# First-layer attention in pairs of heads, with two 64-row score matmuls per pair

### What is the reference?

```python
h = jnp.take(W, x, axis=0)                                  # (2, 1024, 256)
xn = _layernorm(h)
qkv = (xn @ qkv_w + qkv_b).reshape(b, n, 3, 16, 16)
q, k, v = jnp.moveaxis(qkv, 2, 0)                           # (2, 16, 1024, 16)
attn = jax.nn.softmax(jnp.einsum('bnhd,bmhd->bhnm', q, k) * 16 ** -0.5, axis=-1)
out = jnp.einsum('bhnm,bmhd->bnhd', attn, v).reshape(b, n, c) @ proj_w + proj_b
h = h + out
# then a feed-forward of width 1024, and the second layer (another attention, a mixture of experts)
```

### Which lines change?

Attention goes by pairs of heads. The stacks of a pair's even head lie in rows 0 to 63, those of its odd head in rows 64 to 127, and each plain score contracts over 64 rows only: the two heads' matmuls stand one behind the other in the program, in different rows of the array and different banks. VectorE reduces both banks in one instruction of 1024 elements with two results. Eight steps go to a pair of heads, over all 1024 queries, 64 steps to a sequence as before. 24 of 128 pairs of plain scores come before the first step and two in each step after, so 52 steps carry plain scores and 12 don't. In each step the order is one pair of plain scores, two transposed scores, the values (four matmuls of 512 columns, two steps late), the other pair, two more transposed scores. Exponentials are 512 columns wide instead of 1024 and the transposed scores use three banks instead of four. The maximum is turned and loaded once for every pair of heads (8 times a sequence, before 4), and the values have one bank instead of two. All eight products for q and k come ahead of the scores as before. GpSimd clears other rows of the stacks, in four equal memsets; its later memsets of the maximum rows go.

```diff
-    SLOTS = 10
+    SLOTS = 8
-    STEPS = TB * TT
-    UNITS = GH * TT * 2
-    US = 4
-    AHEAD = UNITS + 12
+    PU = TT * TB
+    STEPS = TT
+    NST = HP * STEPS
+    LEAD = 8
+    ST_BANKS = (4, 5, 6)
+    PV_BANK = 7
+    PBUF = 4
+    LAG = 2
+    def made(n):
+        return min(HP * PU, PU + LEAD + 2 * n)
+    def values_at(n):
+        hp, kt = n // STEPS, n % STEPS
+        if hp and kt == LAG:
+            return []
+        last = n - LAG
+        return [m for m in ([last - 1, last] if hp and kt == LAG + 1 else [last]) if 0 <= m < NST]
...
 # GpSimd
-                    pool.memset(q_stack[NEG:KR, s0:s1, :].bitcast(I32), 0).then_inc(rows_set, 1)
+                    pool.memset(q_rest, 0).then_inc(rows_set, 1)
...
 # ScalarE
-                            act.activation(p_sb[:, n % 2, 2 * jp:2 * jp + 2, :], ps[:, 2 + 2 * jp:4 + 2 * jp, :],
-                                           ACT.Exp, scale=SCALE).then_inc(p_set, 1)
+                        act.activation(p_sb[:, n % PBUF, i, :], ps[:, ST_BANKS[c % 3], :], ACT.Exp, scale=SCALE).then_inc(p_set, 1)
...
 # VectorE
-                dve.tensor_reduce(mx[:, g % 2, n:n + 1], ps[:, u % (RING if u < AHEAD else 2), :], AX.X,
-                                      ALU.max).then_inc(s_max, 1)
+                    dve.tensor_reduce(mx[:, hp % 2, :, t, kh:kh + 1].rearrange("p a o -> p (a o)"),
+                                      ps[:, 2 * (x_ % 2):2 * (x_ % 2) + 2, :], AX.X, ALU.max).then_inc(ring, 1)
...
 # TensorE
+                def score_pair(a):
...
+                    if x_ >= 2:
+                        pe.wait_ge(ring, b * RING + x_ - 1)
+                    for hh in range(2):
+                        half = slice(64 * hh, 64 * hh + 64)
+                        slot = (2 * hp + hh) % SLOTS
+                        ins = pe.matmul(ps[:, 2 * (x_ % 2) + hh, :], q_stack[half, slot, t * P:(t + 1) * P],
+                                        k_stack[half, slot, kh * BANK:(kh + 1) * BANK], start=True, stop=True)
+                    ins.then_inc(s_mm, 1)
...
+                def score_t(n, i):
...
+                    if c >= 3:
+                        pe.wait_ge(p_set, b * 4 * NST + c - 2)
+                    pe.matmul(ps[:, ST_BANKS[c % 3], :], k_stack[0:KR, slot, kt * P:(kt + 1) * P],
+                              q_stack[0:KR, slot, :].rearrange("p (t two c) -> p two t c", two=2, c=P)[:, qb],
+                              start=True, stop=True).then_inc(st_mm, 1)
+                def values(n):
...
+                    for i in range(4):
+                        ins = pe.matmul(ps[32 * i:32 * i + 2 * HD, PV_BANK, :], v_sb[:, kt, 2 * hp + i % 2, :],
+                                        p_sb[:, n % PBUF, i, :], start=(kt == 0), stop=(kt == STEPS - 1))
...
+                for a in range(made(0)):
+                    score_pair(a)
+                    if a % 2 and a // 2 < TT:
+                        v_product(a // 2)
+                for n in range(NST + LAG):
+                    units = range(made(n), made(n + 1)) if n < NST else ()
+                    if n < NST:
+                        for a in units[:1]:
+                            score_pair(a)
+                        score_t(n, 0)
+                        score_t(n, 1)
+                    for m in values_at(n):
+                        values(m)
+                    if n >= STEPS and n % STEPS == LAG:
+                        turn_out(n // STEPS - 1)
+                    if n < NST:
+                        for a in units[1:]:
+                            score_pair(a)
+                        score_t(n, 2)
+                        score_t(n, 3)
```

More of the change, by code:

```diff
@@ L39, in first_layer, with place, place_of_turn @@
     EPS = 1e-5
-    SLOTS = 10
+    SLOTS = 8
+    USES = HEADS // SLOTS
     KR = 128
-    NEG = 4 * HD
-    VC = HD + 1
-    STEPS = TB * TT
-    UNITS = GH * TT * 2
-    US = 4
-    AHEAD = UNITS + 12
[L50 to L59, removed]
+    PU = TT * TB
+    STEPS = TT
+    NST = HP * STEPS
+    LEAD = 8
+    RING = HP * PU + HP
+    ST_BANKS = (4, 5, 6)
[4 more added lines that the diff above has]
+        return min(HP * PU, PU + LEAD + 2 * n)
+    def place(a):
+        return a + max(0, (a - PU - 2) // PU + 1)
+    def place_of_turn(hp):
+        return (hp + 1) * PU + 2 + hp if hp < HP - 1 else RING - 1
+    assert sorted([place(a) for a in range(HP * PU)] + [place_of_turn(hp) for hp in range(HP)]) == list(range(RING))
+    def values_at(n):
[4 more added lines that the diff above has]
+        return [m for m in ([last - 1, last] if hp and kt == LAG + 1 else [last]) if 0 <= m < NST]
     ctx = ExitStack()
@@ L120, in first_layer @@
         eps = at("eps", [P, 1], F32)
[L121 to L125, removed]
+        mx = at("mx", [P, 2, 2, TT, TB], F32)
+        mq = at("mq", [P, 2, TT], F32)
+        nm_hi = at("nm_hi", [2 * TT, P], F32R)
+        nm_lo = at("nm_lo", [2 * TT, P], F32R)
+        rs = at("rs", [P, TT, 2], F32)
         assert top[0] <= EARLY_AT, top[0]
@@ L234, in load_neg_max @@
[L234 to L250, removed]
+                def load_stacks(hp):
+                    for hd in (2 * hp, 2 * hp + 1):
+                        g, j, slot = hd // GH, hd % GH, hd % SLOTS
+                        if hd < SLOTS:
+                            sp.wait_ge(qk_l, b * G * TB + TB * (g + 1))
+                        else:
+                            sp.wait_ge(st_mm, b * 4 * NST + 4 * STEPS * (hp - SLOTS // 2 + 1))
+                        at_row = 64 * (hd % 2)
+                        q = slice(j * HD, (j + 1) * HD)
+                        k = slice(64 + j * HD, 64 + (j + 1) * HD)
+                        for r, (qp, kp) in enumerate(((qk_hi, qk_hi), (qk_hi, qk_lo), (qk_lo, qk_hi), (qk_lo, qk_lo))):
+                            rows = slice(at_row + r * HD, at_row + (r + 1) * HD)
+                            sp.dma_start(q_stack[rows, slot, :].bitcast(F32), qp[q, g, :].bitcast(F32)).then_inc(slot_in[slot], 16)
+                            sp.dma_start(k_stack[rows, slot, :].bitcast(F32), kp[k, g, :].bitcast(F32)).then_inc(slot_in[slot], 16)
@@ new lines, in load_neg_max @@
+                def load_neg_max(hp):
+                    sp.wait_ge(ring, b * RING + place_of_turn(hp) + 1)
+                    for hh in range(2):
+                        slot = (2 * hp + hh) % SLOTS
+                        for row, src in ((64 * (1 - hh), nm_hi), (64 * (1 - hh) + 1, nm_lo)):
+                            sp.dma_start(
+                                q_stack[row:row + 1, slot:slot + 1, :].bitcast(F32).rearrange("o s (t c) -> o (s t) c", c=P),
+                                src[hh * TT:(hh + 1) * TT, :].bitcast(F32),
+                            ).then_inc(nm_in, 16)
@@ L252, in _ @@
+                for hp in range(SLOTS // 2):
+                    load_stacks(hp)
                 sp.wait_ge(v_mm, b * TT + TT)
@@ L254, in _ @@
                 sp.dma_start(w2_raw[:, :, :], w2.rearrange("(m p) n -> p m n", p=P)).then_inc(w12_in, 16)
[L255 to L261, removed]
+                sp.wait_ge(rows_set, b * 4 + 4)
+                load_neg_max(0)
+                for hp in range(1, HP):
+                    load_neg_max(hp)
+                    if hp + SLOTS // 2 - 1 < HP:
+                        load_stacks(hp + SLOTS // 2 - 1)
                 sp.wait_ge(h2_set, b * TT + TT)
@@ L264, in _ @@
             sp.wait_ge(mid_out, 16 * B + 16)
-        NMD = [2 * 16 * (2 if (g * GH % SLOTS) + GH > SLOTS else 1) for g in range(G)]
-        NMC = [sum(NMD[:g + 1]) for g in range(G)]
+        NMD = 4 * 16
         @block.gpsimd
@@ L294, in _ @@
                 pool.wait_ge(v_ones, 2)
-                for n, (s0, s1) in enumerate(((0, GH), (GH, SLOTS))):
+                for hh, rest in ((0, slice(64, P)), (1, slice(0, 64))):
+                    q_rest = q_stack[rest, :, :].bitcast(I32).rearrange("p (s two) n -> p two s n", two=2)[:, hh]
+                    k_rest = k_stack[rest, :, :].bitcast(F32).rearrange("p (s two) n -> p two s n", two=2)[:, hh]
                     pool.sem_inc(past, 1)
-                    pool.memset(q_stack[NEG:KR, s0:s1, :].bitcast(I32), 0).then_inc(rows_set, 1)
-                    pool.wait_ge(rows_set, b * 6 + 2 * n + 1)
+                    pool.memset(q_rest, 0).then_inc(rows_set, 1)
+                    pool.wait_ge(rows_set, b * 4 + 2 * hh + 1)
                     pool.sem_inc(past, 1)
-                    pool.memset(k_stack[NEG:KR, s0:s1, :].bitcast(F32), 1.0).then_inc(rows_set, 1)
-                    pool.wait_ge(rows_set, b * 6 + 2 * n + 2)
+                    pool.memset(k_rest, 1.0).then_inc(rows_set, 1)
+                    pool.wait_ge(rows_set, b * 4 + 2 * hh + 2)
                 pool.wait_ge(c_in, 16 * 6)
@@ L377, in _, with copy_out @@
                                    ACT.Copy).then_inc(v_out, 1)
[L379 to L392, removed]
```

(212 more changed lines are left out.)

74 lines of the change are left out of this document (13 added, 61 removed).

### Where does the old version spend its time?

The page is one execution under the profiler, slowest core; times in us unless marked ns, Lnnn a source line. Parts: engine busy times, 40 slices in busy tenths (PEclk is TensorE's granted clock), DMA queues, the critical chain, the costliest instruction groups (busy, mean ns, idle before and its releaser), DMA issues. The chain is left out here.

```text
span 1104.3 us, 17294 instructions
## 1 busy us (share of the span) xinstructions
PE 934.2 (85%) x5816; PEld 614.2 (56%) x5816; DVE 711.8 (64%) x1254; ACT 488.4 (44%) x634; POOL 165.1 (15%) x102
## 2 busy tenths in 40 slices
PE   0778999999889187899999988948988975998895
PEld 0544545454479163455545457937975454897445
DVE  5798888881184769888878028355575286557438
ACT  1313555557822031455555863123344653334554
POOL 8130010130040603001032004024001100000300
PEclk9998999999999699899999999969998997999898
DMA  4354031200010145404020004082001001000000
GB/s 120 50 98 121 1 57 23 40 2 2 1 39 2 40 67 87 116 1 73 7 40 1 2 1 39 1 192 53 1 1 39 1 21 58 1 1 1 1 1 39
DMA packets 28315, 39.83 MB, mean 36 GB/s; under 512 B 14912, under 2 KB 20928, under 8 KB 27456
## 3 DMA queue, kind: packets, MB, share of 16 engines
q1 hardware_dynamic: 27072, 35.49, 15.2%
q0 software_dynamic: 1152, 3.15, 1.8%
HBM read 17.38 MB, written 4.19 MB: 20 GB/s over the span
## 5 line engine op out<-in xcount | busy, mean ns | idle before, releaser
L393 ACT ACTIVATE p_sb<-ps 128x1024 f32<-128x1024 f32 x256 | 248.5, 1022 | 201.0 <-PE ps L668 201.0
L490 DVE TENSOR_REDUCE mx<-ps 128x1 f32<-128x512 f32 x384 | 262.2, 690 | 54.3 <-PE ps L642 53.3
L642 PE MATMUL ps<-k_stack,q_stack 128*128 128x512 f32 x512 | 218.0, 452 | 30.4 <-DVE mq L496 17.6
L642 PEld LDWEIGHTS ps<-k_stack,q_stack 128*128 128x128 f32 x512 | 92.3, 190 | 137.7 <-DVE mx L490 53.3
L668 PE MATMUL ps<-q_stack,k_stack 128*128 128x512 f32 x512 | 164.6, 410 | 0.0
L682 PE MATMUL ps<-p_sb,v_sb 128*32 128x256 f32 x2048 | 155.3, 389 | 0.8 <-ACT p_sb L393 0.8
L668 PEld LDWEIGHTS ps<-q_stack,k_stack 128*128 128x128 f32 x512 | 91.8, 190 | 36.4 <-ACT p_sb L393 18.0
L682 PEld LDWEIGHTS ps<-p_sb,v_sb 128*32 128x32 f32 x2048 | 44.4, 108 | 73.4 <-issue 62.4
L496 DVE TENSOR_REDUCE mq<-ps 128x1 f32<-128x1024 f32 x64 | 72.6, 1211 | 1.8 <-PE ps L642 1.8
L585 PE MATMUL ps<-ident,xn 128*128 128x128 f32 x96 | 20.8, 374 | 60.3 <-DVE xn L459 60.3
L519 DVE RECIPROCAL rs<-ps 128x16 f32<-128x16 f32 x16 | 4.1, 258 | 88.9 <-PE ps L690 88.9
(11 more groups left out here) (259 smaller groups left out, 1824.8 us busy)
## 6 DMA issues: line engine op xcount, KB each, us to landing
q_stack<-qk_hi SPq DMA_DIRECT2D x64, 64.0 KB, 2.3
k_stack<-qk_hi SPq DMA_DIRECT2D x64, 64.0 KB, 2.4
k_stack<-qk_lo SPq DMA_DIRECT2D x64, 64.0 KB, 2.4
q_stack<-qk_lo SPq DMA_DIRECT2D x64, 64.0 KB, 2.3
w_raw<-in_L_ffn_w_dram SPq DMA_DIRECT2D x4, 1024.0 KB, 6.5
h_mid<-h SPq DMA_DIRECT2D x2, 1024.0 KB, 4.5
h_next<-h_mid SPq DMA_DIRECT2D x2, 1024.0 KB, 4.9
u_h<-h_mid SPq DMA_DIRECT2D x2, 1024.0 KB, 5.7
```

Of the source, the lines that this page charges most:

```text
L393: act.activation(p_sb[:, n % 2, 2 * jp:2 * jp + 2, :], ps[:, 2 + 2 * jp:4 + 2 * jp, :], ACT.Exp, scale=SCALE).then_inc(p_set, 1)
L490: dve.tensor_reduce(mx[:, g % 2, n:n + 1], ps[:, u % (RING if u < AHEAD else 2), :], AX.X, ALU.max).then_inc(s_max, 1)
L642: pe.matmul(ps[:, u % ring, :], q_stack[0:KR, slot, t * P:(t + 1) * P], k_stack[0:KR, slot, kh * BANK:(kh + 1) * BANK], start=True, stop=T ...
```

### How long did it take before?

| quantity | value |
|---|---|
| median of 3 runs | 1105.69 us (1105.46 to 1108.58) |
| profiled execution, span | 1104.3 us |
| TensorE (PE) busy | 934.2 us, 85% |
| VectorE (DVE) busy | 711.8 us, 64% |
| ScalarE (ACT) busy | 488.4 us, 44% |
| plain scores, PE, x512 | 218.0 us |
| transposed scores, PE, x512 | 164.6 us |
| values, PE, x2048 records | 155.3 us |
| exponentials, ACT, x256 | 248.5 us |

### What was expected?

TensorE was taken to bound the full steps. A sequence's attention summed to 235 us against 248.5; with normalisation some 2 us earlier, about 15 us a sequence, 30 in all, were saved: 1076 us, range 1038 to 1112.

### Faster or slower?

New time over old: 1.0143, so slower.

The kernel after takes 1122.8 us (median of 4 runs, 1117.9 to 1125.22) against 1106.06 us beside it; the ratio is 1.0143, with a 95% interval of 1.0117 to 1.017. It is slower by 16.7 us, and outside the forecast range of 1038 to 1112.

The account below looks back on a forecast made before the run.

Parts of the forecast that it names:

- TensorE was taken to bound the full steps: In full steps before the change, TensorE was busy 155.65 of 157.5 us, VectorE 127.79 and ScalarE 89.83.
- The two 64-row matmuls of a pair were taken to run at the same time: In the plain scores of a full step, two pairs were to take 0.46 us instead of 0.92.
- Five changes of shape: In each full step on TensorE, five switches between matmuls of different tile shape, 0.85 us together.
- a step of 3.1 us: Full step on TensorE: predicted 3.1 us against 3.38 before, or 3.25 with turned outputs and maxima.
- The rival that was named: 64-row pairs run one after the other, adding 0.46 us to 104 steps, 48 us: 1124 us; chance of slower 0.18.
- together 235 us against 248.5: One sequence's attention: full steps, steps without plain scores, tail and stretch ahead were to take 235 us against 248.5.
- 52 full steps: The steps with plain scores in a sequence, predicted to take 169 us.
- 12 steps without plain scores: The steps of a sequence without plain scores, predicted at 2.4 us each, 28 us together.
- the tail: The end of a sequence's attention, counted after the 12 steps without plain scores, predicted at 3 us.
- Ahead of the steps 35 us were forecast: Before the first step: 24 reduces 27 us, waits for stacks and first maximum's DMA perhaps 8, against 46 before.
- GpSimd's shorter memsets: Ahead of the scores, shorter memsets were to free VectorE's normalisation some 2 us earlier.

### Why was the prediction wrong?

**The main cause.** New waits around the steps cost more than the faster steps and the shorter stretch ahead of them win. With three of them taken away and all else as changed the kernel takes 1092.7 us instead of 1122.8, 30.1 us less, which is more than the whole loss of 16.7 us against the kernel before. Alone, loading the first maximum (the row maximum that the first transposed scores need) ahead of the fourth pair's stacks and the weights gives 16.0 us; six instead of three banks for the transposed scores in the steps without plain scores gives 8.4. The turn of the last maximum one step later was not run alone; the remaining 5.7 us of the sum include it, and about 3 us between the two profiled executions are dips of the granted clock that only the kernel after had. Taking the waits away is not the only way back: with the waits left in place and the plain scores of a pair put back to 128 rows, one after the other, the kernel takes 1107.4 us, 15.4 less, about half of it in the first ten steps of the two sequences (3.7 us each), which leave the low clock sooner.

**What was right.** TensorE was taken to bound the full steps, with VectorE and ScalarE below it: VectorE's reduces waited 117.4 us for plain scores. The two 64-row matmuls of a pair were taken to run at the same time: two records last 0.50 us together. Five changes of shape at 0.17 us and a step of 3.1 us were forecast; the trace leaves 0.95 us for the five, 0.19 each, and shows 3.18 us a step. The Trainium skill, TensorEngine Tiling (Array Packing), section Key Properties, says that a change of the tiling mode drains TensorE; a cost of 0.19 us for each change fits that, though it is what remains of a step and no run here shows the drain itself.

**The rival that was named**, the pairs run one after the other and so slower, was priced at 1124 us, next to the 1122.8 measured. That is chance: the pairs did run side by side. The rival was mis-priced too: with 128-row plain scores one after the other a step is 0.1 us shorter, not 0.46 longer, as three changes of shape go with the pairs.

**The step that failed** is the sum "together 235 us against 248.5" for a sequence's attention, and in it above all the term for the full steps. The attention took 254.5 us (50.0 to 304.5):

- 52 full steps were put at 169 us, 3.25 each with the turned outputs and maxima. They took 180.1 (89.4 to 269.5), 11.1 more. Eight of them took 27.3 us instead of 26.0, as TensorE stands for the copy of the result and for VectorE where a pair's outputs and maxima are turned (transposed on TensorE): over the 49 steps at the high clock that is 8 us. Behind the last plain scores the last maximum is turned at once and TensorE stands 1.5 us. The first three steps took 10.9 us (89.4 to 100.3) instead of 9.75, though two of them have no values yet: the granted clock, 0.50 from about 72 us on and for the first 9.9 us of the steps, was not in the sum. One of these steps without values takes 3.75 us (91.63 to 95.38), and its matmuls 2.2 at the high clock; by that the low clock cost an estimated 4.5 us.
- 12 steps without plain scores were put at 2.4 us, the average of the kernel before, and the tail at 3, together 31. They took 35.0 (269.5 to 304.5). The kernel before has four banks for transposed scores. With three the fourth score waits for an exponential and a step takes 2.6 us; with six it takes 2.13.
- Ahead of the steps 35 us were forecast: 27 for 24 reduces and 8 for waits. It took 39.4. That allowance was right: TensorE waited 7.2 us for the first maximum, ready at 74.4 us but issued behind 64 stack loads and two 1 MB weight loads in the same queue, and 0.8 us later the first exponential began. So this wait explains the loss against the kernel before, which has no such wait, and not the miss. What was too small is the 27: the plain scores ended at 81.4 us, 31.4 after the start. VectorE's reduces did follow each other every 1.13 us, but combining and negating the first maximum took another 2.6 us, and the rest were waits for TensorE.
- GpSimd's shorter memsets were to free the normalisation some 2 us earlier. They did, by 3.4 us, but nothing of it reached the scores: the first pair of plain scores began at 50.04 us as before (49.97), as it waits for the stacks of two heads.

The first three add up to the miss for a sequence: 11.1 + 4.0 + 4.4 = 19.5 us, which is 254.5 - 235. If the second sequence is taken like the first, that is 39 of the 47 us between 1076 and 1122.8, and the 2 us of the last point are another 4.

**Whether side by side itself pays.** It doesn't in this order. With the three waits gone, 128-row plain scores one after the other are still 5.1 us faster (1087.6 against 1092.7), or 4.3 by the ratios to the kernel before. Most of the gain lies in the first steps, which leave the low clock 7 us sooner (at 85 instead of 92 us), the rest in the 0.1 us a step. An order with the two pairs of a step next to each other, and so with fewer changes of shape, was not tried.

What stays open is the granted clock: why it rises later in the first steps with 64-row pairs, and why it dips in some sequences and not in others. The stretch from the last copy to the second layer norm takes 15.5 us with a dip and 14.0 without. The kernel after also fell to the low clock amid the full steps of its second sequence (0.54 from 580.4 to 584.1 us), which the kernel before and those with 128-row plain scores didn't.

### What carries over to other kernels?

When a change regroups work, redo the sum for each stretch and for each ring of buffers, and not only for the step that the change is about: here the step came out within 3%, and the first DMA, a ring one bank shorter and the last turn decided the sign. A small transfer that starts a stage is better issued ahead of the bulk that nobody needs yet; here that was worth 16.0 us. Before two small matmuls are put side by side, count the changes of shape that come with them: here, between full-size neighbours, they cost at least as much as the second matmul (three changes, 0.57 us, against 0.46 for the two matmuls saved in a step).

### What did the runs show of the hardware?

- Side by side shortens the two matmuls, not the step. Two 64-row matmuls last 0.50 us against 0.62 to 0.73 for two of 128 rows, but among other shapes a pair holds TensorE 0.43 us against 0.46 to 0.58. The Trainium skill, TensorEngine Tiling (Array Packing), section Theoretical Speedup, gives up to a factor of two for 64 rows; what is left of it here is below that, as the changes of shape take the rest.
- TensorE's clock can stay low into a stage that keeps it busy. While VectorE's reduces set the pace ahead of the steps, TensorE was busy 5.25 of 9.0 us with pairs and stood at 1.2 GHz; the first steps then ran 9.9 us at that level with TensorE busy throughout (9.89 us). With 128-row matmuls in place of the pairs the steps began at 1.2 GHz too, but were at 2.4 GHz after 3.6 us.
- Four 4 KB loads behind two of 1 MB: the last was issued by 83.7 us and the matmul that needs it began at 88.6, 4.9 us later. Issued ahead of them, by 77.0 us, the loads were there when the matmul's turn came at 81.0.
